# Gating graph in blocks of 32 chunks, 20 tiles of expert work beside it, and expert biases added on VectorE

### What is the reference?

```python
# layer 2: the gate is a graph attention of 4 heads x 4 experts over 32768 edges and 2048 loops
h = (x_flat @ W_gat).reshape(M, HEADS, NUM_EXPERTS)
e = leaky_relu(a_src[src] + a_dst[dst]);  ee = exp(e - segment_max(e)[dst])
alpha = ee / (segment_sum(ee)[dst] + 1e-16)
agg = segment_sum(h[src] * alpha[:, :, None]).reshape(M, 16) + b_gat
scores = layernorm(agg).reshape(M, 4, 4).mean(1)
topk_s, topk_i = top_k(scores, 2);  w = softmax(topk_s)
for ei in range(4):                                  # W1: 256 x 512, W2: 512 x 256
    g = where(topk_i == ei, w, 0.0).sum(-1)
    hh = gelu(x @ W1[ei] + b1[ei])
    out = out + g[..., None] * (hh @ W2[ei] + b2[ei])
# layer 4: gate = softmax(x @ Wr + br) over 8 experts of three 256 x 256 layers
#          (the first two with batch norm and relu), last bias bo[e], all weighted by the gate
```

### Which lines change?

- The gating graph is cut into blocks of 32 chunks: 288 chunks (16 of padding more), 9 blocks of 8 quads. Tiles of the chain are 128 wide where they were 64, and 8 borders between blocks are folded in place of 16.
- 20 tiles of experts run beside it. One expert of four tiles is 8 pieces (4 of the hidden layer, 4 of the output), 160 pieces in all, 18 to a block, spread over its 8 quads (two or three pieces each); the spots inside the softmax chain get none, since the counts are capped at the 18 of the block.
- Results of the first 12 tiles stay in SBUF. Those of the last 8 go to DRAM through a buffer of 256 KB and are read back (4.2 MB in two transfers) when the experts' stage begins.
- `experts` loses the stage that turns the gates and adds biases. Ready tiles get their bias as they leave PSUM; for the others VectorE adds bias x gate with one more operation per tile and expert. The biases are spread over the 128 partitions by their load.
- The experts' stage of layer 2 computes 5 tiles (a block of four and one of one). Weighting the 20 ready tiles is spread over the four experts of its first block. Layer 4 still computes 25.
- The constant of chunk numbers that the sorting of this graph used is made by an iota on GpSimd.

```diff
...
-        self.chunks = -(-(edges // P + tiles) // (RING * QUAD)) * (RING * QUAD)
+        self.chunks = -(-(edges // P + tiles) // block) * block
...
+    PIECES = 8
+
+    def __init__(self, xT, w1, b1, w2, b2, y, y_late):
+        self.xT, self.w1, self.b1, self.w2, self.b2, self.y, self.y_late = xT, w1, b1, w2, b2, y, y_late
+        self.experts, self.tiles, self.early = w1.shape[1], y.shape[1] + y_late.shape[0], y.shape[1]
+        self.pieces = self.tiles // 4 * self.experts * self.PIECES
+        assert w1.shape[3] == 4 * P and self.early % 4 == 0 and self.tiles % 4 == 0
 
     def open(self, nc, s, name):
         self.nc = nc
         self.hidden = s.enter_context(nc.sbuf_tensor(f"{name}_hidden", [P, 4, 4 * P], F32))
+        self.leaving = s.enter_context(nc.sbuf_tensor(f"{name}_leaving", [P, 2, D], F32))
         self.psH = s.enter_context(nc.psum_tensor(f"{name}_psH", [P, 2, 512], F32))
         self.psY = s.enter_context(nc.psum_tensor(f"{name}_psY", [P, 2, 512], F32))
         self.made, self.shaped, self.finished, self.yielded = (
             s.enter_context(nc.semaphore(f"{name}_{n}")) for n in ("made", "shaped", "finished", "yielded"))
-
-    def tensor(self, pe, blk, e, share):
-        item = blk * self.experts + e
-        if share < 2:
-            for m in (2 * share, 2 * share + 1):
-                wait_after(pe, self.shaped, 4 * item + m - 1)
-                for k in range(KD):
-                    last = self.nc.tensor.matmul(self.psH[:, m % 2, :], self.w1[:, e, k, m * P:(m + 1) * P],
-                                                 self.xT[:, k, bass.ds(blk * (4 * P), 4 * P)], start=(k == 0),
-                                                 stop=(k == KD - 1))
-                last.then_inc(self.made, 1)
+        self.sent = s.enter_context(nc.semaphore(f"{name}_sent"))
+
+    def place(self, p):
+
+        item, part = divmod(p, self.PIECES)
+        return (item, *divmod(item, self.experts), part)
+
+    def leaves(self, p):
+
+        item, blk, e, part = self.place(p)
+        first = blk * 4 + part - 5
+        return (2 * item + part // 7 - self.early * self.experts // 2, first - self.early) if (
+            part in (5, 7) and first >= self.early) else None
+
+    def tensor(self, pe, p):
+        item, blk, e, part = self.place(p)
+        if part < 4:
+            wait_after(pe, self.shaped, 4 * item + part - 1)
+            for k in range(KD):
+                last = self.nc.tensor.matmul(self.psH[:, part % 2, :], self.w1[:, e, k, part * P:(part + 1) * P],
+                                             self.xT[:, k, blk * (4 * P):(blk + 1) * (4 * P)], start=(k == 0),
+                                             stop=(k == KD - 1))
+            last.then_inc(self.made, 1)
         else:
-            half = share - 2
+            t = part - 4
             pe.wait_ge(self.shaped, 4 * item + 4)
-            wait_after(pe, self.yielded, 2 * item + half - 1)
-            for t in range(2):
-                for k in range(4):
-                    last = self.nc.tensor.matmul(self.psY[:, half, t * D:(t + 1) * D],
-                                                 self.hidden[:, k, (2 * half + t) * P:(2 * half + t + 1) * P],
-                                                 self.w2[:, e, k, :], start=(k == 0), stop=(k == 3))
+            if t % 2 == 0:
+                wait_after(pe, self.yielded, 2 * item + t // 2 - 1)
+            for k in range(4):
+                last = self.nc.tensor.matmul(self.psY[:, t // 2, t % 2 * D:(t % 2 + 1) * D],
+                                             self.hidden[:, k, t * P:(t + 1) * P], self.w2[:, e, k, :],
+                                             start=(k == 0), stop=(k == 3))
             last.then_inc(self.finished, 1)
 
-    def scalar(self, act, blk, e, share):
-        item = blk * self.experts + e
-        for m in (2 * share, 2 * share + 1):
-
-            act.wait_ge(self.made, 4 * item + m + 1)
-            self.nc.scalar.activation(self.hidden[:, m, :], self.psH[:, m % 2, :], ACT.Gelu,
-                                      bias=self.b1[:, e, m:m + 1]).then_inc(self.shaped, 1)
-
-    def vector(self, v, blk, e, half):
-        item = blk * self.experts + e
-        v.wait_ge(self.finished, 2 * item + half + 1)
-        self.nc.vector.tensor_copy(self.y[:, bass.ds(blk * 4 + 2 * half, 2), e, :],
-                                   self.psY[:, half, :].rearrange("p (t d) -> p t d", t=2)).then_inc(self.yielded, 1)
+    def scalar(self, act, p):
+        item, blk, e, part = self.place(p)
+        if part < 4:
+            act.wait_ge(self.made, 4 * item + part + 1)
+            self.nc.scalar.activation(self.hidden[:, part, :], self.psH[:, part % 2, :], ACT.Gelu,
+                                      bias=self.b1[:, e, part:part + 1]).then_inc(self.shaped, 1)
+
+    def vector(self, v, p):
+        item, blk, e, part = self.place(p)
+        if part in (5, 7):
+            half, left = part // 7, self.leaves(p)
+            v.wait_ge(self.finished, 4 * item + part - 3)
+            if left is None:
+                out = self.y[:, blk * 4 + 2 * half:blk * 4 + 2 * half + 2, e, :]
+            else:
+                out = self.leaving[:, :, :]
+                wait_after(v, self.sent, 16 * left[0])
+            self.nc.vector.tensor_tensor(out, self.psY[:, half, :].rearrange("p (t d) -> p t d", t=2),
+                                         self.b2[:, e, :].unsqueeze(1).broadcast_to([P, 2, D]),
+                                         ALU.add).then_inc(self.yielded, 1)
+
+    def sync(self, sp, p):
+        item, blk, e, part = self.place(p)
+        left = self.leaves(p)
+        if left is not None:
+            n, first = left
+            sp.wait_ge(self.yielded, 2 * item + part // 7 + 1)
+            sp.dma_start(self.y_late[first:first + 2, :, e, :].rearrange("t p d -> p t d"),
+                         self.leaving[:, :, :]).then_inc(self.sent, 16)
+
+    def all_sent(self, sp):
+        sp.wait_ge(self.sent, 16 * (self.y_late.shape[0] // 2 * self.experts))
...
-        def beside_share(q):
-
-            return (q // 16, q // RING % 4, q % RING) if beside is not None and q < 16 * beside.blocks else None
+        GAPS = 5
+        per_block = -(-beside.pieces // NB) if beside is not None else 0
+
+        def pieces(k, spot):
+
+            if beside is None or not 0 <= k < NB:
+                return range(0)
+            a, b = (min(n * per_block // BQ, per_block) for n in (spot, spot + 1))
+            return range(min(k * per_block + a, beside.pieces), min(k * per_block + b, beside.pieces))
...
-                        if k < NB:
-                            share = beside_share(q)
-                            if share is not None and share[2] == RING - 1:
-                                for half in range(2):
-                                    beside.vector(v, share[0], share[1], half)
+                        for p in pieces(k, i - 1) if i else ():
+                            beside.vector(v, p)
                     for n in range(K if k else 0):
                         add(k * BQ - 1, n)
+                    for p in pieces(k, BQ - 1):
+                        beside.vector(v, p)
                     if k < NB:
                         softmax(k)
+                    for spot in range(BQ, BQ + GAPS):
+                        for p in pieces(k, spot):
+                            beside.vector(v, p)
                 assert aside is None or next(aside_steps, "done") == "done"
 
             @block.gpsimd
...
+                    k, i = divmod(q - 1, BQ)
+                    for spot in (*range(BQ - 1, BQ + GAPS),) if i == 0 else (i - 1,):
+                        for p in pieces(k - (i == 0), spot):
+                            beside.sync(sp, p)
...
+                for spot in range(BQ - 2, BQ + GAPS):
+                    for p in pieces(NB - 1, spot):
+                        beside.sync(sp, p)
+                if beside is not None:
+                    beside.all_sent(sp)
...
-                        if k < NB and beside_share(k * BQ + i) is not None:
-                            beside.tensor(pe, *beside_share(k * BQ + i))
+                        beside_spot(k, i)
...
-        gateT = sb("gateT", [E, NP])
         psA = s.enter_context(nc.psum_tensor(f"{name}_psH", [P, 4, 512], F32))
         psB = s.enter_context(nc.psum_tensor(f"{name}_psY", [P, 2, 2, 512], F32))
-        turned, copied, biased, taken = sem("turned"), sem("copied"), sem("biased"), sem("taken")
-
-        with nc.Block() as block:
-            @block.tensor
-            def _(pe):
-                for t in range(NT):
-                    wait_after(pe, copied, t - 3)
-                    nc.tensor.transpose(psA[0:E, t % 4, 0:P], gate[:, t, :], c.ident[:, :]).then_inc(turned, 1)
-                for t in range(NT):
-                    pe.wait_ge(copied, t + 1)
-                    wait_after(pe, taken, t - 1)
```

(131 more changed lines are left out.)

23 lines of the change are left out of this document (10 added, 13 removed).

### What does the profiler show before the change?

How to read it: one execution, slowest core, us unless ns; L and a number is a source line. 1 busy time by engine, 2 the same in 40 slices (tenths; PEclk the granted TensorE clock), 3 DMA queues, 4 the chain that set the end, 5 groups by cost and what they waited for, 6 DMA issues and landing times. The chain is left out here.

```text
span 4050.1 us, 48966 instructions
## 1 busy us (share of the span) xinstructions
PE 2640.7 (65%) x11175; PEld 1676.4 (41%) x11176; DVE 2322.4 (57%) x6339; ACT 1140.4 (28%) x2912; POOL 1809.8 (45%) x1878
## 2 busy tenths in 40 slices
PE   0345656336656527777549876887846863899998
PEld 0233434134334315455426642333324542555655
DVE  5467878747766573333443157888877998311111
ACT  0233434125545513444312100000003430222233
POOL 1177777337777733545600006777736962000000
PEclk9877877667877866777559985555558996699999
DMA  1555555135546513111200018999946750200000
GB/s 43 120 132 132 132 131 129 15 101 131 132 114 134 121 33 73 25 22 24 31 1 1 16 65 277 347 348 342 350 153 190 219 163 18 52 1 0 0 0 32
DMA packets 353207, 440.57 MB, mean 109 GB/s; under 512 B 96404, under 2 KB 294358, under 8 KB 353038
## 3 DMA queue, kind: packets, MB, share of 16 engines
q0 software_dynamic: 82688, 223.62, 20.5%
q1 hardware_dynamic: 247054, 194.57, 16.4%
q10 hardware_dynamic: 23296, 20.46, 1.7%
HBM read 363.82 MB, written 74.66 MB: 108 GB/s over the span
## 5 line engine op out<-in xcount | busy, mean ns | idle before, releaser
L2447 POOL DMA_INDIRECT c_a_rows<-table,g_src_col x832 | 807.7, 971 | 430.5 <-issue 237.3
L1044 POOL DMA_INDIRECT r_a_rows<-table,r_a_slot x416 | 395.6, 951 | 556.6 <-DVE r_a_slot L956 426.5
L2541 PE MATMUL c_a_psA<-c_a_rows,c_a_onehot 128*128 128x273 f32 (+1 forms) x1664 | 517.9, 449 | 89.7 <-ACT c_a_rows L2480 64.1
L1073 PE MATMUL r_a_psE<-r_query_parts,r_a_onehotT 128*128 x1248 | 342.1, 413 | 143.2 <-DVE r_store L1000 97.3
L2338 DVE TENSOR_TENSOR c_agg<-c_agg,c_a_psA 128x273 f32 (+1 forms) x832 | 355.3, 427 | 103.0 <-PE c_a_psA L2541 69.7
L2541 PEld LDWEIGHTS c_a_psA<-c_a_rows,c_a_onehot 128*128 128x128 f32 x1664 | 322.7, 214 | 209.0 <-ACT c_a_rows L2480 113.2
L2447 POOL DMA_INDIRECT t_a_rows<-table,g_src_col x272 | 257.8, 948 | 257.6 <-PE t_a_psA L2541 120.6
L2470 ACT ACTIVATE c_a_onehot<-iota,g_lane_col 128x128 f32<-128x128 f32 x832 | 265.7, 390 | 295.3 <-PE c_a_psA L2541 281.2
L3103 DVE SCALAR_TENSOR_TENSOR xs<-l_e_psY,l_gate,xs 128x256 f32 (+1 forms) x200 | 83.6, 477 | 436.7 <-PE l_e_psY L3065 436.7
L1370 POOL TENSOR_TENSOR r_c_rows<-r_c_rows,r_store 128x256 f32<-128x256 f32 x312 | 232.3, 773 | 108.8 <-DMA r_c_rows<-spill 107.5
L3086 ACT ACTIVATE l_e_hidden<-l_e_psH,l_bias,l_scale 128x512 f32<-128x512 f32 (+1 forms) x224 | 162.7, 731 | 377.4 <-PE l_e_psH L3053 377.0
(11 more groups left out here) (614 smaller groups left out, 4632.5 us busy)
## 6 DMA issues: line engine op xcount, KB each, us to landing
spill<-r_a_rows SPq DMA_DIRECT2D x104, 512.0 KB
r_c_rows<-spill SPq DMA_DIRECT2D x104, 512.0 KB, 4.9
c_a_lanes<-g_lane_rows SPq DMA_DIRECT2D x208, 128.0 KB, 3.3
c_a_rows<-table,g_src_col POOLq DMA_INDIRECT x832
r_a_lanes<-g_lane_rows ACTq DMA_DIRECT2D x104, 128.0 KB
t_a_lanes<-g_lane_rows SPq DMA_DIRECT2D x68, 128.0 KB, 3.0
r_a_kinds<-g_type_rows ACTq DMA_DIRECT2D x104, 64.0 KB
r_a_rows<-table,r_a_slot POOLq DMA_INDIRECT x416
```

What stands on the lines that cost most here:

```text
L1044: nc.gpsimd.indirect_dma_start(out=rows[:, b, k, :], out_offset=None, in_=table[:, :], in_offset=bass.IndirectOffsetOnAxis(ap=slot[:, b, k ...
L1073: last = nc.tensor.matmul(psE[:, h, n, i * NV:(i + 1) * NV], onehotT[:, h, k, :], nodes_flat[:, bass.ds(tiles[k] * (PARTS * NV) + part * N ...
L2447: nc.gpsimd.indirect_dma_start(out=rows[:, q % RQ, k, 0:width + H], out_offset=None, in_=table[:, :], in_offset=bass.IndirectOffsetOnAxis( ...
L2541: nc.tensor.matmul(psA[:, n % BANKS, 0:RW], onehot[:, q % RING, k, :], rows[:, q % RQ, k, :], start=True, stop=True).then_inc(summed, 1)
```

### How fast was the old version?

| what | us |
|---|---|
| median of three runs | 4052.83 |
| the profiled execution, and its span | 4052.09, 4050.1 |
| gating graph: first expanding matmul, first chain's transpose, last chain's transpose, last sum | 1574.1, 1593.6, 2039.9, 2058.1 |
| gates turned and biases added, layer 2: first matmul, start of the last add | 2101.4, 2128.2 |
| layer 2 experts: start of the last weighted add | 2311.3 |
| gates turned and biases added, layer 4: start of the first copy of a turned gate, start of the last add | 3488.8, 3515.1 |
| layer 4 experts: start of the last weighted add | 4035.4 |
| gathers of the gating graph on GpSimd: first, last of 272 | 1571.1, 2023.6 |

### What was expected?

TensorE was taken to set the time where the change acts, idling in softmax chains. Loop +11, folding -8, experts -115, biases -54, waits +8 sum to -158, 3895 us; 3897 was said for store waits, range 3875 to 3925.

### What happened to the run time?

New time over old: 0.9564, so faster.

The changed kernel takes 3874.85 us (median of four runs, 3873.09 to 3881.67) where the kernel before took 4053.38 us: a ratio of 0.9564, 95% interval 0.9547 to 0.9581, or 178.5 us less. The time forecast was 3897 us in a range of 3875 to 3925; the measured one lies at the lower edge of the range, 0.15 us outside it.

The account below looks back on a forecast made before the run.

Parts of the forecast that it names:

- the folding: Behind the gating graph's loop: folding of the slots halves, 8 us less.
- a reserve of 2 us for stores: Small waits on stores, for which the forecast said 3897 us where its sum gave 3895.
- That TensorE sets the time in the graph loop, by pieces, quads and chains: Gating graph: expert matmuls fill TensorE, which idles in each block's closing softmax chain; a block after takes 53.5 us.
- 11 us more than before: Gating graph's loop: last chain at 2036 against 2040, but eight quads' sums follow, not four; ends 11 us later.
- The chain at 8.8 us and the slow clock behind it at 3.8 us, paid nine times and not 17: Gating graph's block ends: about 8.8 us of chain and 3.8 us of slow clock, chain paid 9 times, not 17.
- 1 us more for wider tiles: Gating graph, each block after the change: 1 us for wider tiles and waits on Gelu.
- 30.7 us for a block with experts: Gating graph before the change: a block with expert work takes 30.7 us, including four quads and the chain.
- Eight tiles worth 115 us in their stage: Layer 2's experts' stage keeps 5 tiles of 13, at 14.3 us of matmuls a tile: 115 us less.
- Biases, 27 us a stage: Bias stages go on both sides, 27 us each, 54 us less; replacements on VectorE hide under TensorE.
- Eight microseconds of waits in the experts' stage: First experts' stage: 8 us of waits added, for VectorE's weighing and 4.2 MB to wait for, against 72 us of TensorE.
- 19 us more: First experts' stage: VectorE weighs 20 ready tiles x 4 experts x 0.48 = 38 us, 19 us more.
- The way to slower, no full clock within a block: Gating graph: pieces at half speed add about 30 us to each of nine blocks, near 4160 us; slower 0.015.

Follow-up runs that it names:

- the repeat: The whole change run once more, unchanged, on another chip beside the kernel with packed pieces: 3866.98 us, ratio 0.9573 to the kernel before.

### Why the time fell by 178 us, and where the forecast stood

**The main cause.** No single part does it. By stages of profiled executions, two parts of 55 us each, one of 44 and one of 17 make up the fall. Blocks of 32 in place of 16 shortened the graph loop by 45.9 us with 12 tiles beside it (by 61.3 with 20), and the folding behind it by 8.9 us: 55 us. The bias stages cost 28 us in layer 2 and 27 in layer 4, and with them alone put back the stages were longer by 28.4 and 27.3 us: 55 us. The graph loop gained 43.6 us, at blocks of 16 and 12 tiles, from the way its pieces are laid out: 26.5 of it because they are spread over all blocks (with them packed into twelve of 17 blocks again the loop took 466.9 us and not 440.4), 17.1 from finer pieces and their order within a block, of which timelines show 15 as a shorter wait of TensorE ahead of each chain (1.86 and not 3.14 us); no run separates these. The move of eight more tiles out of their own stage gave 17 us: the loop takes 93.2 us more for them, their stage 110.7 less. Together 55 + 55 + 44 + 17 = 171 us, which is what the stages that the change acts on show (3.7 - 8.8 - 139.0 - 27.0 = -171.1). The shares go with the order in which the parts are taken off, as the 45.9 and 61.3 us for the same step show.

Whole times bear out the steps between changed kernels: blocks of 32 are worth 55 us by them too (3944 to 3889 us with 12 tiles), the even spread 26. They bear out the comparison with the kernel before less closely. On the two other chips six runs gained 7 to 15 us less than their stages differ from the one trace of the kernel before, which is of the first chip. Of the parts, only the 17.1 us hang on that trace alone; it may be that the kernel before drew the faster clock there in stretches that vary from execution to execution, but no trace shows it.

The forecast was 3897 us in a range of 3875 to 3925, 156 us less than before, and 178.5 us less were measured. Of the 22 us between, the graph loop made 7, the folding 1, layer 2's experts 5, a reserve of 2 us for stores 2, the stages that the change leaves alone 4, and the difference between the profiled executions and the medians 3.

**That TensorE sets the time in the graph loop, by pieces, quads and chains: right in kind.** The forecast made a block of 18 pieces and eight quads 53.5 us long; the trace shows 49.6 to 55.0 us, 52.4 in the mean once the last block's two missing pieces are added. It put the loop at 11 us more than before, and it came to 3.7 us more: 1.1 us less for each block.

**The chain at 8.8 us and the slow clock behind it at 3.8 us, paid nine times and not 17: near enough after the change, wrong as a saving.** With 1 us more for wider tiles the forecast had 13.6 us a block after the change, and 52.4 - 39.9 = 12.5 us were measured, with tiles twice as wide and pieces that wait for Gelu. But that price does not hold for blocks of 16 chunks under the new layout: one with six pieces takes 25.4 us in the mean of 15, with 14.4 us of pieces and quads in it, so 11.0 us go to the chain and the clock; with ten pieces it takes 32.6 us, which leaves 10.8. Eight chains fewer gave 61 us at 20 tiles and 46 us at 12, where eight times 12.6 are 101. The 12.6 us of the kernel before also held 1.3 us of a wait that the old order of VectorE's work caused. The sum still came out, since it was made from the blocks' whole length and not from the saving.

**What was overlooked: the last five blocks of before.** The forecast used 30.7 us for a block with experts and did not price the blocks without. They took 21.8 us each at a granted clock of 0.51, with TensorE busy 54.56 of 108.6 us. Six pieces of 1.84 us put in such a block lengthen it only from 21.7 to 25.4 us (both from the run with blocks of 16 and 12 tiles spread evenly), 3.7 us for 11.0 us of matmuls; the eight pieces of a block of before had cost 8.9 us. Work is cheapest where there is none yet, and the clock moves with it: from first to last chain 0.79 and then 0.51 before, 0.89 after. How much of the saving is filled idle time and how much is the clock, no run separates. The Trainium skill says in "TensorE: Matmul & The Clock Gate", section "Loop structure matters more than you think", that a loop nest with a long wait for a DMA between its matmuls leaves the engine at the slow clock, and one with dense matmuls does not. The trace agrees, though the waits here are for other engines: 0.51 in blocks without expert work, 0.79 with it.

**Eight tiles worth 115 us in their stage: right, and half of the story.** The stage of layer 2 fell by 139.0 us, of which 28 are the biases and 111 the tiles. Read by itself, this looks like the reason for the gain. With 12 tiles beside blocks of 32 the kernel took 3889 us and with all 20 it took 3867, on two chips where the kernel before takes 4035 and 4036 us; with blocks of 16 it took 3944 us with 12 tiles and 3942 us with 20. So the forecast was right to charge the tiles to the loop too, where its eleven more microseconds were the balance of longer blocks and fewer chains. A tile costs 13.6 us in the loop at blocks of 16 and 11.7 us at blocks of 32, against 13.8 us in its own stage.

**Biases, 27 us a stage: right.** In layer 4 the experts' stage held TensorE busy for 519 us with 83 us of work on VectorE and with 168.

**Eight microseconds of waits in the experts' stage: none.** The tiles read back were waited for by VectorE alone, 2.75 and 3.41 us, and the stage is as long as its matmuls. This made 5 us of the error. The forecast's "19 us more" to weigh mixes two measures: 80 operations of 0.48 us against the busy time of 48; by either measure alone it is 13 to 15 us more, and all of it was hidden. The 2 us added for waits on stores were about right: one such wait cost the loop some 3 us.

**The way to slower, no full clock within a block: did not come.** Sixteen expert matmuls of 256 columns took 6.02 us behind a chain and such a group 3.70 us later in the block; behind each of the eight chains the full clock was back by the second quad.

**What the forecast could not hold.** The stages before the gating graph were 9.2 us shorter and those from layer 2's experts to layer 4 6.4 us longer in the first trace of the change. In one of them, which projects for the gating graph, the same matmuls ran at either clock. TensorE's timeline in the kernel before:

```profile
1536.73 3.45 PE L1662 MATMUL t_h_psP<-t_weights,f_xT 128*128 128x24 f32 x16
```

The same group in the changed kernel:

```profile
1535.95 1.86 PE L1653 MATMUL t_h_psP<-t_weights,f_xT 128*128 128x24 f32 x16
```

In another execution of the unchanged change the same group took 3.45 us again. So about 5 us of the difference between the two traces are chance. The stretch ahead of layer 4's experts varies likewise, from 46.0 us at a granted clock of 0.57 to 52.6 at 0.50 over eight executions; in the two traces compared above it was the slow one both times, so the 27 us of layer 4 are free of it. The relation attention's gathers differ likewise (527.8, 536.5 and, in the repeat, 530.1 us, with the DMA engines taken up throughout); their cause was not followed up.

### What carries over to other kernels?

When work is laid beside a chain-bound loop, price an iteration without it too, and at which clock it runs: spread evenly, the first pieces cost a third of their length (3.7 us for 11.0), while work heaped on some iterations pays more and leaves the others slow. Put what only drains a result behind what the next step of the chain needs in an engine's stream; four adds behind a copy that waits for the last expert matmul cost 1.3 us in every block with expert work. And when a stage shrinks by as much as was moved out of it, measure the place it went to before calling that the gain: 111 us less there were 93 us more here.

### What was not expected of the hardware?

- TensorE's clock was granted at half (0.51) through 109 us in which it was busy for half of the time in short groups; with pieces in every quad it was 0.81 to 0.89 over the loop, though every chain still brought it down for up to one quad (6.02 in place of 3.70 us).
- The clock of one and the same stage can differ between executions of the same program: 1.86 or 3.45 us for 16 matmuls of 24 columns, 5 us over the stage. The Trainium skill's page "TensorE: Matmul & The Clock Gate", in Part 1, calls the point at which the clock rises run-variable. The runs here agree: in eight executions of kernels that are alike in that stage the group took 1.86 us in three and 3.45 us in five, and the stretch with that stage between 49.1 and 54.7 us.
- 4.2 MB came back from DRAM within 12.7 us of their issue (2087.05 to 2099.78), 330 GB/s, with TensorE busy throughout at a granted clock of 0.89. Yet a store of 256 KB from the buffer of the late tiles, 2.2 us to land in the median of 16, took 5.9 us once in the first trace and 5.7 us once in the repeat; no run shows why.
